# Gated cross-attention and a quantised feed-forward layer: the preparation ahead of the tile loop put in another order

### Which function is being tuned?

```python
def xattn(x, context, ...):                      # x is layer-normalised once before
    xn = layernorm(x) * gamma + beta
    q = xn @ w_q;  k, v = split(context @ w_kv)  # 16 heads
    attn = softmax(q * SCALE @ k.T)
    return ((attn @ v) @ w_out + b_out) * tanh(gate)

def ffn(x, ...):
    xq = fake_quant(x)                           # one scale from max|x| over everything
    h = silu(xq @ quant(w_gate).T) * (xq @ quant(w_up).T)
    return fake_quant(h) @ quant(w_down).T       # weights: one scale per row

x = x + tanh(g_xattn) * xattn(layernorm(x), ctx)
x = x + tanh(g_ffn) * ffn(layernorm(x))
```

### What was edited?

Five things move. The V projection and the transposes of x group 1 come after the scores of tile 0. On GpSimd, tile 0 is normalised and lowered ahead of x groups 2 and 3, and the two last calls of `low` go into the first two pairs of the tile loop, which are unrolled. The maxima, scales and inverses of the gate and up weights are taken one block at a time: block 0 before the loop, blocks 1 to 5 in the odd step of each pair on VectorE. ScalarE takes exponentials and upper halves of the first tiles between the parts of the value products. Banks are assigned anew, and TensorE's waits follow the new order.

```diff
@@ GpSimd
             low(0)
             low(1)
-            pool.wait_ge(s_job, V_JOBS[-1] + 1)
+            pool.wait_ge(s_job, J_VT)
             (three memsets of pads)
+            normalise(0, 0)
+            low_half(0, 0)
             normalised(2)
             normalised(3)
-            normalise(0, 0)
-            low_half(0, 0)
-            low(2)
             normalise(1, 1)
             low_half(1, 1)
-            low(3)
-            with pool.Fori(1, TILES // 2 - 1) as pair:
+            for pair in (1, 2):
+                for u in range(2):
+                    normalise(2 * pair + u, u)
+                    low_half(2 * pair + u, u, pair)
+                low(pair + 1)
+            with pool.Fori(3, TILES // 2 - 1) as pair:
@@ ScalarE
-                if n + 1 in V_JOBS:
-                    projected(V_JOBS, vT, 1.0, [V_JOBS.index(n + 1)])
-            affine(1)
...
+            affine(1)
+            projected(J_V, vT, 1.0, [0])
+            exps(0, 0)
+            projected(J_V, vT, 1.0, [1, 2])
             values(range(0, 4))
-            exps(0, 0)
-            values(range(4, 12))
             high_half(0, 0)
+            values(range(4, 8))
             exps(1, 1)
+            values(range(8, 12))
...
             def weight_rounds(f):
                 act.wait_ge(s_wi, f + 1)
+                act.wait_ge(s_winv, f + 1)
@@ VectorE
+            def block_largest(f):
+                dve.tensor_reduce(wmax[:, bass.ds(f, 1), :], wf[:, bass.ds(f, 1), :, :], AX.X, ALU.max,
+                                  apply_absolute_value=True).then_inc(s_wlarge, 1)
+            def block_scale(f):
+                dve.wait_ge(s_wlarge, f + 1)
+                dve.tensor_scalar(wscale[:, bass.ds(f, 1), :], wmax[:, bass.ds(f, 1), :], 1.0 / QMAX, None, ALU.mult)\
+                    .then_inc(s_wscale, 1)
+            def block_inverse(f):
+                dve.wait_ge(s_wscale, f + 1)
+                dve.reciprocal(winv[:, bass.ds(f, 1), :], wscale[:, bass.ds(f, 1), :]).then_inc(s_winv, 1)
-            def step(i, par):
+            def step(i, par, f=None):
                 front(i, par, base)
                 residual(t, tp)
+                if f is not None: block_largest(f)
                 sums(i, par, 0)
                 moments(t, tp)
+                if f is not None: block_scale(f)
                 sums(i, par, 1)
                 sums(i, par, 2)
                 mean_var(t, tp)
+                if f is not None: block_inverse(f)
                 inverse(i, par)
...
+            softmax_sums(0, 0)
             value_low_halves(range(0, 4))
-            softmax_sums(0, 0)
-            value_low_halves(range(4, 8))
             front(1, 1, NB3, True)
-            value_low_halves(range(8, 12))
+            value_low_halves(range(4, 12))
             softmax_sums(1, 1)
             front(2, 0, 0)
-            dve.wait_ge(s_wf, 16 * 6)
-            link(dve.tensor_reduce(wmax[:, :, :], wf[:, :, :, :], AX.X, ALU.max, apply_absolute_value=True), s_wmax)
-            link(dve.tensor_scalar(wscale[:, :, :], wmax[:, :, :], 1.0 / QMAX, None, ALU.mult), s_wmax)
-            link(dve.reciprocal(winv[:, :, :], wscale[:, :, :]), s_wmax)
             softmax_sums(2, 0)
+            front(3, 1, NB3)
             (gate numbers)
-            front(3, 1, NB3)
+            softmax_sums(3, 1)
             residual(0, 0)
+            block_largest(0); block_scale(0); block_inverse(0)
             (maximum, scale, inverse of w_down)
-            softmax_sums(3, 1)
...
-                for u in range(2):
-                    step(i + u, u)
+                f = dve.snap(pair - 1)
+                step(i, 0)
+                step(i + 1, 1, f)
@@ TensorE
             for i in range(KD):
                 transposed_x(0, i)
-            for q in range(len(KJ)):
-                scores_products([M_FIRST + 2 * q])
-                project(V_JOBS, wv_sb, [q])
-            scores_products(range(M_FIRST + 2 * len(KJ), len(PER_HEAD), 2))
-            for i in range(KD):
-                transposed_x(1, i)
+            scores_products(range(M_FIRST, len(PER_HEAD), 2))
             scores(0, 0, NB3)
+            for i in range(KD):
+                transposed_x(1, i)
+            project(J_V, wv_sb)
             value_pair(0)
             value_pair(1)
             pe.wait_ge(s_sub, 3)
-            awake(6, NB3)
-            value_pair(2)
-            value_pair(3)
-            pe.wait_ge(s_xlo, 2 * KD)
             scores(1, 0, NB3)
-            value_pair(4)
-            value_pair(5)
+            for p in range(2, len(VALUES) // 2):
+                value_pair(p)
+            pe.wait_ge(s_sub, 3 * 2)
+            awake(6, NB3 + 2)
             for i in range(KD):
                 transposed_x(2, i)
             scores(2, 0, 0)
             for i in range(KD):
                 transposed_x(3, i)
-            for n in range(J_X3, JOBS):
-                was_read(n)
             pe.wait_ge(s_pads, 3)
-            pe.wait_ge(s_sub, 3 * 2)
-            awake(5, NB3)
             attend(0, 0, 0, 0, True)
+            for n in range(J_X2, JOBS):
+                was_read(n)
             scores(3, 0, NB3)
             attend(1, 0, 1, 0, True)
+            pe.wait_ge(s_xlo, 2 * KD)
+            for t in (4, 5, 6, 7):
+                scores(t, 0, NB3 * (t % 2), t - 2)
+                attend(t - 2, 0, t % 2, t // 2 - 1)
             pe.wait_ge(s_xlo, 4 * KD)
-            for t in (4, 5):
-                scores(t, 0, NB3 * (t % 2), t - 2)
-                attend(t - 2, 0, t % 2, 1)
-            with pe.Fori(3, TILES // 2 - 1) as pair:
+            with pe.Fori(4, TILES // 2 - 1) as pair:
```

More of the change, by code:

```diff
@@ L232, in flamingo_gated_cross_attention_then_quantised_ffn @@
         s_xlo = sem("xnT_lo_ready")
-        s_wmax = sem("w_max_step")
+        s_wlarge = sem("gate_up_block_max")
+        s_wscale = sem("gate_up_block_scale")
+        s_winv = sem("gate_up_block_inverse")
+        s_wmax = sem("w_down_max_step")
         s_wready = sem("w_scales_ready")
@@ L317, in flamingo_gated_cross_attention_then_quantised_ffn @@
         J_X0 = J_M + M_FIRST
-        J_X1 = J_M + KD * len(MJ) + KD + len(KJ)
-        V_JOBS = [J_X0 + KD + 3 * q + 2 for q in range(len(KJ))]
-        J_VT = J_X1 + KD
+        J_X1 = J_M + KD * len(MJ) + KD
+        J_V = J_X1 + KD
+        J_VT = J_V + len(KJ)
         J_X2 = J_VT + KD * len(MJ)
@@ L326, in of_M @@
         def of_M(k):
-            return J_M + k if k < M_FIRST else J_M + k + KD + min((k - M_FIRST) // 2, len(KJ))
+            return J_M + k if k < M_FIRST else J_M + k + KD
         J_X = [J_X0, J_X1, J_X2, J_X3]
         TURN = [3, 4, 5, 0, 1, 2, 6, 7]
-        bank_of = [TURN[n % 8] for n in range(J_X1)] + [6, 7]
-        bank_of += [TURN[3 + n % 5] for n in range(J_X2 - J_VT)] + [6, 7] * KD
+        bank_of = [TURN[n % 8] for n in range(J_X1)]
+        bank_of += [TURN[3 + n % 5] for n in range(J_X2 - J_X1)] + [3, 4, 5, 7]
         assert len(bank_of) == JOBS
@@ L690, in done, with projected @@
                 ins.then_inc(s_read[bank_of[n]], 1)
-            def projected(jobs, dst, scale, qs):
+            def projected(j0, dst, scale, qs):
                 for q in qs:
                     a, z = KJ[q]
-                    n = jobs[q]
+                    n = j0 + q
                     done(n, read(n, dst[:, a:z, :].rearrange("p r n -> p (r n)"),
@@ L750, in _ @@
                     .then_inc(s_small, 16)
-            projected(range(J_K, J_COL), kT, SCALE, range(3))
+            projected(J_K, kT, SCALE, range(3))
             done(J_COL, read(J_COL, cols[:, :], bank(J_COL)[:, 0:3 * KD]))
@@ L990, in step @@
                 residual(t, tp)
+                if f is not None:
+                    block_largest(f)
                 dve.wait_ge(s_x2, t + 1)
@@ L993, in step @@
                 moments(t, tp)
+                if f is not None:
+                    block_scale(f)
                 sums(i, par, 1)
@@ L997, in step @@
                 mean_var(t, tp)
+                if f is not None:
+                    block_inverse(f)
                 inverse(i, par)
@@ L1044, in _ @@
             dve.reciprocal(sc[:, 8:10], sc[:, 6:8]).then_inc(s_tgate, 1)
-            front(3, 1, NB3)
+            softmax_sums(3, 1)
             dve.wait_ge(s_tgate, 3)
             residual(0, 0)
+            dve.wait_ge(s_wf, 16 * 6)
+            block_largest(0)
+            block_scale(0)
+            block_inverse(0)
             dve.wait_ge(s_wd, 16 * 2)
@@ L1140, in _ @@
                     .then_inc(s_xcd, 1)
+            dve.wait_ge(s_wscale, FB + 1)
             dve.tensor_scalar(gus[:, :, :], wscale[:, :, :], sc[:, 11:12], None, ALU.mult).then_inc(s_gus, 1)
@@ L1253, in _, with project @@
             ins.then_inc(s_job, 1)
[L1255 to L1259, removed]
+            def project(j0, w):
+                for q, (a, z) in enumerate(KJ):
+                    n = j0 + q
                     if w is wk_sb and q < 2:
```

(32 more changed lines are left out.)

### What did one profiled run look like?

One profiled execution on the slowest core, in us unless ns is written; L12 is line 12 of the kernel. 1 busy time (PEld: TensorE's weight loads), 2 busy tenths in 40 slices (PEclk: granted clock), 3 DMA queues, 4 the chain that ended last, 5 costly groups with the idle time before them and its releaser, 6 DMA issues.

```text
span 203.1 us, 4309 instructions
## 1 busy us (share of the span) xinstructions
PE 182.7 (90%) x1328; PEld 126.8 (62%) x1331; DVE 168.1 (83%) x382; ACT 129.4 (64%) x262; POOL 143.4 (71%) x182
## 2 busy tenths in 40 slices
PE   5699987878799779999999999999998899988990
PEld 2578865445567547776777667758884544434880
DVE  0058569999999996999999999999968689988982
ACT  3129664837625687776878768788444699992900
POOL 4006725768999988687779777798940767685794
PEclk9999999999999999999999999999999999999997
DMA  5999970068573999998639889465682000000047
GB/s 133 326 357 386 322 215 6 2 128 158 103 136 64 183 172 199 228 174 168 125 73 227 207 167 217 81 134 103 129 216 81 3 2 0 0 0 5 0 187 226
DMA packets 65824, 28.67 MB, mean 141 GB/s; under 512 B 56177, under 2 KB 63505, under 8 KB 65809
## 3 DMA queue, kind: packets, MB, share of 16 engines
q1 hardware_dynamic: 65077, 28.48, 60.3%
q10 hardware_dynamic: 732, 0.01, 0.2%
HBM read 8.81 MB, written 2.10 MB: 54 GB/s over the span
## 4 chain that ended last, share of the span: by engine, by line
PE 52%; POOL 15%; DVE 13%; DMA 8%; issue 5%; ACT 4%; SPq 0%; POOLq 0%; DVEq 0%; ACTq 0%
PE bank L1326 16%; PE bank L1312 15%; POOL Ssb L585 4%; POOL M L675 4%; DMA PT<-area 4%; POOL area L593 4%; PE bank L1265 4%; PE bank L1277 4%; DMA area<-in_L_xattn_w_kv_dram 4%; PE bank L1491 3%; PE bank L1414 3%; PE bank L1242 2%; POOL xnT L573 2%; DVE Ssb L940 1%; DVE area L1164 1%
## 5 line engine op out<-in xcount | busy, mean ns | idle before, releaser
L1312 PE MATMUL bank<-M,xnT 128*128 (+2 forms) x288 | 52.6, 337 | 0.8 <-DVE M L1018 0.6
L1326 PE MATMUL bank<-VW,PT 128*128 (+3 forms) x420 | 48.1, 272 | 2.5 <-DMA PT<-area 2.5
L585 POOL TENSOR_TENSOR Ssb<-Ssb,rs 128x385 f32<-128x385 f32 (+1 forms) x46 | 39.3, 883 | 12.6 <-DVE rs L956 12.6
L1326 PEld LDWEIGHTS bank<-VW,PT 128*128 128x128 f16 (+1 forms) x420 | 40.8, 98 | 9.4 <-issue 3.2
L593 POOL TENSOR_TENSOR area<-Ssb,area 128x385 f16<-128x385 f32 (+1 forms) x45 | 42.4, 972 | 2.5 <-ACT area L720 2.5
L1312 PEld LDWEIGHTS bank<-M,xnT 128*128 128x128 f16 (+1 forms) x288 | 27.9, 98 | 21.9 <-DVE M L1018 0.8
L720 ACT ACTIVATE area<-Ssb 128x385 f16<-128x385 f32 (+1 forms) x45 | 24.3, 547 | 18.1 <-POOL Ssb L585 17.1
L933 DVE TENSOR_REDUCE mx<-bank 128x5 f32<-128x385 f32 (+1 forms) x48 | 27.3, 578 | 5.4 <-PE bank L1312 5.2
L940 DVE TENSOR_TENSOR Ssb<-bank,mx 128x385 f32<-128x385 f32 (+1 forms) x48 | 26.3, 575 | 0.0
L952 DVE TENSOR_REDUCE sm<-Ssb 128x5 f32<-128x385 f32 (+1 forms) x48 | 25.7, 572 | 0.4
L734 ACT ACTIVATE Ssb<-Ssb 128x385 f32<-128x385 f32 (+1 forms) x48 | 22.8, 534 | 1.2 <-DVE Ssb L940 1.2
(11 more groups left out here) (142 smaller groups left out, 280.2 us busy)
## 6 DMA issues: line engine op xcount, KB each, us to landing
area<-blank SPq DMA_DIRECT2D x5, 512.0 KB, 3.7
x_sb<-in_x_dram SPq DMA_DIRECT2D x4, 512.0 KB, 13.3
out_dram<-M SPq DMA_DIRECT2D x6, 256.0 KB, 2.4
Ssb<-blank SPq DMA_DIRECT2D x1, 1280.0 KB, 6.3
area<-in_L_xattn_w_q_dram SPq DMA_DIRECT2D x1, 1024.0 KB, 11.1
area<-in_L_xattn_w_kv_dram SPq DMA_DIRECT2D x1, 1024.0 KB, 14.6
area<-in_L_xattn_w_out_dram SPq DMA_DIRECT2D x1, 1024.0 KB, 17.5
wdf<-in_L_ffn_w_down_dram SPq DMA_DIRECT2D x1, 704.0 KB, 5.9
```

Source lines behind the costliest of these rows:

```text
L585: pool.tensor_tensor(v, v, wide(rs, par, c), ALU.mult).then_inc(s_norm, 1)
L1312: ins = pe.matmul(banks[base + c][:, 0:HB[c] * KEYS], xnT[:, a, kd, bass.ds(i * P, P)], rhs, start=k == 0, stop=k == 3 * KD - 1)
L1326: ins = pe.matmul(banks[6 + par][:, 0:D], PT[0:n, par, a, j, :], rhs, start=a + j + m == 0, stop=a == 1 and j == JB - 1)
```

### What were the times without the change?

| | |
|---|---|
| time, median of 3 runs (lowest to highest) | 204.91 us (203.92 to 206.35) |
| the profiled execution | 204.94 us, span 203.1 us |
| busy: TensorE, VectorE, ScalarE, GpSimd | 182.7, 168.1, 129.4, 143.4 us |
| V projection on TensorE, in the chain of waits | 1.77 + 1.77 + 1.25 = 4.79 us |
| a tile in the loop: scores + weighted values on TensorE, in the chain | 3.14 + 3.28 us |
| a tile in the loop: normalise + lower half on GpSimd | 2.54 + 2.83 us |

### Faster or slower?

The kernel now needs 0.93% more time.

The changed kernel takes 206.66 us (median of 4 runs, 205.84 to 207.53) against 204.57 us of the kernel before (203.92 to 206.35). The ratio is 1.0093, with a 95% interval of 1.0051 to 1.0135. The profiled execution took 206.56 us.

A forecast was written before the change was run, and what follows sets the result against it. The prediction took TensorE to set the pace in the attention loop, waiting for GpSimd ahead of it. 5 to 5.5 us gained, 3 returned and under 1 lost were summed to about 2.7 less: 202.2 us, between 199.6 and 204.6.

The forecast's parts named there:

- The first scores start at about 24.5 instead of 29.14 us: Ahead of the attention loop: V projection (4.79 us) and 1.0 us of x transposes leave the stretch before TensorE's first scores.
- 5 to 5.5 us gained by tile 3, and kept: Early tiles: work removed ahead of them brings tile 3's weighted values about 5 us sooner; the sum counts 5 to 5.5.
- Tile 2's normalisation: On GpSimd ahead of tile 2: with two x lowerings no longer before it, it comes about 8 us sooner.
- GpSimd's lowerings give back 3 us, as its pair takes 14.4 us against TensorE's 12.84: Tile loop, after tiles 3 and 5: two tiles of 5.4 us plus 3.6; each pair gives back about 1.5 us.
- VectorE's fuller loop costs under 1 us, 12.8 us a pair: Tile loop: VectorE's 5.96 us step grows 0.9 us every second tile, costing up to 1 us over five pairs.
- The sum itself: Whole kernel: 5 to 5.5 us gained, 3 returned, under 1 lost, nothing changed after the loop: about 2.7 us less.
- The other side that I named: Tile loop: VectorE limits, 13.4 instead of 12.84 us for five pairs; with GpSimd's lowerings, 205.5 us; no own chance given.

### Why was the prediction wrong?

The forecast was 202.2 us, 2.7 us less; measured were 206.66 us, 2.1 us more. The main cause is the pair of x lowerings that the change put into the tile loop on GpSimd, behind tiles 3 and 5. With them alone put back ahead of the loop the changed kernel took 204.83 us, a ratio of 0.9998 to the kernel before; put into the loop of the kernel before, with nothing else changed, they made it 1.4% slower (207.20 us). Two steps failed: what the lowerings give back, and that the lead at tile 3 counts in full to the end.

- *The first scores start at about 24.5 instead of 29.14 us.* Right: 24.58. They took 4.83 instead of 3.30 us, behind 3.04 us of waiting, as the granted clock was 0.86 from 20 to 32 us. That cost at most about 0.2 us at tile 0's weighted values: with the lowerings and the maxima both put back the scores ran at full clock and these started at 51.55, here at 51.77, and both had waited 1.6 us for the transposed VW.
- *5 to 5.5 us gained by tile 3, and kept.* The size was nearly right on TensorE: 4.37 us at tile 3's weighted values, 4.55 us at tile 6's scores. Tile 2's normalisation came 6.5 us sooner (54.97 against 61.47), not 8. But the sum carried this lead to the end, and the loop's other engines didn't have it. VectorE now takes tile 3's sums ahead of w_down's maximum and a first block's, which stand ahead of tile 4 instead: it was 4.67 us ahead at tile 3's sums and 1.26 us at tile 4's first maxima (66.26 against 67.52). So a good part of the lead would have gone without the lowerings too; that part is read from the starts, and no run takes it apart. It fits that with the lowerings ahead of the loop the kernel was only level with the kernel before.
- *GpSimd's lowerings give back 3 us, as its pair takes 14.4 us against TensorE's 12.84.* This term failed. When tile 6's weighted values end, the change is 0.94 us behind, so it has lost 5.5 us since it was 4.55 ahead: 2.88 us between tile 6's scores and tile 4's weighted values, 1.66 us because these took 5.10 instead of 3.44 us, then 0.6 us ahead of tile 6 and 0.35 us in its product, which took 3.79 us at full clock (1.00 from 95 to 100 us); why it did stays open.
- *Why it was mis-sized.* I set GpSimd's work for a pair against TensorE's, as if GpSimd always had work. It hadn't: it waited 2.11, 2.61 and 1.30 us between tile 2 and tile 6, each time for its own tile's sums or upper half, and the lowerings fell outside these gaps. They delayed tile 4's normalisation to 73.93 although its sums were ready at 71.90. ScalarE has tile 4's upper half ahead of tile 5's exponentials, so these began at 76.93, with their last input ready at 75.18. VectorE waited 1.43 us for them, and tile 5's normalisation began at 80.55. A late GpSimd came back to itself through two other queues. The Trainium skill (TensorE: Matmul & The Clock Gate, section "Architectural detail: the array is 16× 32×32, not 1× 128×128") says that ScalarE's and VectorE's queues are strictly first in, first out; the 1.75 us that tile 5's exponentials stood with their input ready agrees.
- *The clock was no term of the sum.* TensorE waited 2.71 us for tile 4's transposed lower half, and the granted clock from 81 to 87 us was 0.72, which means that it stood at the lower level, 1.2 of 2.4 GHz, for part of it. The Trainium skill (TensorE: Matmul & The Clock Gate, section "HAM oscillation — how this bites in real kernels") tells of matmuls that run at half clock after waits for a DMA; the trace agrees with 5.10 against 3.44 us. Yet the late lowering costs time without it: with ten matmuls on no result in that wait tile 4 took 3.44 us, and tile 6 still waited 1.88 us; and of the four executions of the kernel before with only the lowerings moved, the two at a granted clock of 0.997 and 0.998 took 205.99 and 206.34 us against 204.54.
- *VectorE's fuller loop costs under 1 us, 12.8 us a pair.* Right in size: a pair takes 12.67 us on VectorE (96.36 to 109.02 to 121.69) against 12.84 on TensorE. So late work is hardly caught up, and at the loop's end the lag showed: from 0.94 us behind after tile 6 to 1.56 at the last transposes, 0.6 us. With one maximum ahead of the loop instead, the last transposes lagged 0.11 us and the time was 205.72 us, but its ratio (1.0027 to 1.0094) overlaps that of the change, so this smaller part rests on the traces.
- *The sum itself.* Its terms, 5 to 5.5 us gained, 3 returned and up to 1 lost, make 1.0 to 2.5 us less, which is 202.4 to 203.9 us and not 2.7 less. The slip is 0.2 to 1.7 us of a miss of 4.5 us.
- *The other side that I named* was VectorE at 13.4 us a pair. The time did come out on that side, but that isn't how: GpSimd's lateness made it.

What stays open is how much the order of V and the first tiles is worth by itself: with the lowerings and the maxima both put back the kernel took 204.13 us, ratio 0.9986 (0.9956 to 1.0015), while its profiled execution stood 1.97 us ahead. That execution had a granted clock of 0.999, the other nine 0.976 to 0.991; whether the clock takes the gain there isn't shown. Lowering the groups in GpSimd's idle time ahead of tile 4 wasn't tried.

### What carries over to other kernels?

Work that moves from the preparation into a loop isn't paid from an engine's share of idle time: look at where the gaps stand, and for what the engine waits in them. Here 3.6 us of extra work on GpSimd held the next tile 2.0 us beyond its inputs, although the engine had just stood idle for 4.7 us, and the wait that this opened on TensorE cost 1.66 us of its clock as well. Count a gain at the start only as far as every engine of the loop has it: TensorE was 4.37 us ahead at tile 3's weighted values, VectorE 1.26 us at the next tile's maxima.

### What did the runs show of the hardware?

In these traces the granted clock doesn't go by the length of one wait alone. After a wait of 2.71 us the weighted values of a tile took 5.10 us (granted clock 0.72 from 81 to 87 us). After 1.89 us, with ScalarE's order changed, they took 5.35 us (0.67 from 95 to 100), and after 1.88 us, with ten matmuls put into the wait before, 5.31 us (0.62 from 98.5 to 103). But after 2.20 us, with the maxima undone, the same product ran at full clock (1.00; 20 matmuls in 2.35 us, then 0.30 us of waiting, then 10 in 1.27). The first scores show it too: behind 3.04 us of waiting they took 4.83 us in the changed kernel, and behind 3.03 us 3.30 us with the lowerings and the maxima put back. What else decides, the runs don't tell.
